# Fused group norm and fire block with a 3x3 convolution by row pairs: the fourth sub-tile computed as the other three, with chunk statistics moved

## The diff under test

Sub-tile 3 is computed as the others: SUM once into the odd bank, `base` on VectorE, then UPPER and LOWER. In VectorE's order, the second low part of the upper band (`low_upper(.., 1)`) comes one step later, after the last odd addition; the statistics of chunk 3's upper piece move from the first step of the next image to the time of the squeezes; chunk 2's and chunk 1's lower statistics come one place later. On ScalarE the two sums over chunk 0's lower piece move from the end of an image into the second step of the next, and the high part of the lower band's squeezed rows (`round_rows(.., 1)`) is made at the end of the image, with its low part on GpSimd.

```diff
--- before.py
+++ after.py
@@ -48,8 +48,6 @@
 
 
     SUM, DIFF, UPPER, LOWER = range(PLANES)
-
-    FOUR = (0, 1, 2)
 
     E1_TILES = [(0, 0), (1, 0), (0, 1), (1, 1), (2, 0), (3, 0), (2, 1), (3, 1)]
 
@@ -334,31 +332,21 @@
                 wait(pe, diff_kept, i * SUBS + s)
                 plane(shared_banks, s // MC, DIFF, s % MC, True, True).then_inc(diff_done, 1)
 
-            def upper_rows(i, s):
-                wait(pe, even_added, i * SUBS + s)
-                plane(even_banks, s // MC, SUM, s % MC, True, False)
-                pe.wait_ge(p_low_done, i * SUBS + s // MC * 2 + 2)
-                plane(even_banks, s // MC, UPPER, s % MC, False, True).then_inc(even_done, 1)
-
-            def lower_rows_sum(i, s):
-                wait(pe, odd_added, i * SUBS + s)
-                plane(odd_banks, s // MC, SUM, s % MC, True, False)
-
-            def lower_rows(i, s):
-                plane(odd_banks, s // MC, LOWER, s % MC, False, True).then_inc(odd_done, 1)
-
             def sum_plane(i, s):
                 wait(pe, odd_added, i * SUBS + s)
                 plane(odd_banks, s // MC, SUM, s % MC, True, True).then_inc(sum_done, 1)
 
             def upper_plane(i, s):
                 pe.wait_ge(p_low_done, i * SUBS + s // MC * 2 + 2)
-
-                pe.wait_ge(e1_relu, i * E1S + SUB_OF_E1.index(s) + 1)
+                if s in SUB_OF_E1:
+
+                    pe.wait_ge(e1_relu, i * E1S + SUB_OF_E1.index(s) + 1)
+                else:
+                    pe.wait_ge(even_added, i * SUBS + s)
                 plane(even_banks, s // MC, UPPER, s % MC, True, True).then_inc(even_done, 1)
 
             def lower_plane(i, s):
-                pe.wait_ge(base_done, 2 * (i * len(FOUR) + FOUR.index(s) + 1))
+                pe.wait_ge(base_done, 2 * (i * SUBS + s + 1))
                 plane(odd_banks, s // MC, LOWER, s % MC, True, True).then_inc(odd_done, 1)
 
             def period(i, has_next, has_second):
@@ -400,9 +388,9 @@
                     for n in range(QUARTERS):
                         squeeze(i + 1, 1 - b, n)
                 diff_plane(i, 3)
-                upper_rows(i, 3)
-                lower_rows_sum(i, 3)
-                lower_rows(i, 3)
+                sum_plane(i, 3)
+                upper_plane(i, 3)
+                lower_plane(i, 3)
 
             def keep_busy(count):
 
@@ -513,7 +501,6 @@
                 round_planes(i, 1, 0)
                 round_planes(i, 1, 1)
                 relu1(i, 1)
-                round_rows(i, 1)
                 relu3(i, 0, 0)
                 if i > 0:
                     store3(i - 1, 3)
@@ -521,12 +508,13 @@
                 relu1(i, 2)
                 relu3(i, 0, 1)
                 keep_diff(i, 1)
-                if i == 0:
-                    for n in range(2):
-                        statistic(1, 1, 1, n)
+                if has_next:
+                    statistic(i + 1, 1 - b, 1, 0)
                 relu1(i, 3)
                 store1(i, b, 0, 0)
                 relu3(i, 1, 0)
+                if has_next:
+                    statistic(i + 1, 1 - b, 1, 1)
 
                 relu1(i, 4)
                 keep_diff(i, 2)
@@ -562,11 +550,9 @@
                     keep_diff(i, 3)
                     round_planes(i + 1, 0, 0)
                     round_planes(i + 1, 0, 1)
+                    round_rows(i + 1, 1)
                 store3(i, 2)
                 relu3(i, 3, 0)
-                if has_second:
-                    statistic(i + 2, b, 1, 0)
-                    statistic(i + 2, b, 1, 1)
                 if not has_next:
                     for h in range(HALVES):
                         act.wait_ge(last_added, h + 1)
@@ -602,6 +588,7 @@
             round_rows(0, 0)
             for group in range(2):
                 round_planes(0, 0, group)
+            round_rows(0, 1)
             images_run(period)
 
         @block.gpsimd
@@ -639,7 +626,6 @@
                     finish3(i - 1, 3, 1)
                 low_lower(i, 0)
                 low_lower(i, 1)
-                s_split_low(i, 1)
                 add1(i, b, 1)
                 finish3(i, 0, 0)
                 add1(i, b, 2)
@@ -655,6 +641,7 @@
                 finish3(i, 2, 1)
                 if has_next:
                     s_split_low(i + 1, 0)
+                    s_split_low(i + 1, 1)
                 finish3(i, 3, 0)
 
             for g in range(BANDS):
@@ -673,6 +660,7 @@
 
             pool.wait_ge(p_low_done, 1)
             s_split_low(0, 0)
+            s_split_low(0, 1)
             images_run(period)
 
         @block.vector
@@ -775,60 +763,49 @@
                 block = stage[(i * SUBS + s) % STAGES][:, :, :]
                 dve.wait_ge(diff_kept, i * SUBS + s + 1)
                 stage_free(i, s)
-                dve.wait_ge(sum_done, i * len(FOUR) + FOUR.index(s) + 1)
+                dve.wait_ge(sum_done, i * SUBS + s + 1)
                 dve.tensor_tensor(of_parity(block, 0), pixels(odd_banks), diff[:, :, :, :],
                                   ALU.add).then_inc(base_done, 1)
                 dve.tensor_tensor(of_parity(block, 1), pixels(odd_banks), diff[:, :, :, :],
                                   ALU.subtract).then_inc(base_done, 1)
 
             def add_even(i, s):
-                block = stage[(i * SUBS + s) % STAGES][:, :, :]
-                if s in FOUR:
-                    dve.wait_ge(base_done, 2 * (i * len(FOUR) + FOUR.index(s)) + 1)
-                    other = of_parity(block, 0)
-                else:
-                    dve.wait_ge(diff_kept, i * SUBS + s + 1)
-                    stage_free(i, s)
-                    other = diff[:, :, :, :]
+                rows_of = of_parity(stage[(i * SUBS + s) % STAGES][:, :, :], 0)
+                dve.wait_ge(base_done, 2 * (i * SUBS + s) + 1)
                 dve.wait_ge(even_done, i * SUBS + s + 1)
-                dve.tensor_tensor(of_parity(block, 0), pixels(even_banks), other, ALU.add).then_inc(even_added, 1)
+                dve.tensor_tensor(rows_of, pixels(even_banks), rows_of, ALU.add).then_inc(even_added, 1)
 
             def add_odd(i, s):
-                block = stage[(i * SUBS + s) % STAGES][:, :, :]
-                if s in FOUR:
-                    dve.wait_ge(base_done, 2 * (i * len(FOUR) + FOUR.index(s)) + 2)
+                rows_of = of_parity(stage[(i * SUBS + s) % STAGES][:, :, :], 1)
+                dve.wait_ge(base_done, 2 * (i * SUBS + s) + 2)
                 dve.wait_ge(odd_done, i * SUBS + s + 1)
-                dve.tensor_tensor(of_parity(block, 1), pixels(odd_banks),
-                                  of_parity(block, 1) if s in FOUR else diff[:, :, :, :],
-                                  ALU.add if s in FOUR else ALU.subtract).then_inc(odd_added, 1)
+                dve.tensor_tensor(rows_of, pixels(odd_banks), rows_of, ALU.add).then_inc(odd_added, 1)
 
             def period(i, has_next, has_second):
                 b = i % 2
-                if has_next:
-                    statistics(i + 1, 1 - b, 0, 1)
                 if i > 0:
                     add_odd(i - 1, 3)
+                low_upper(i, 1)
                 combine(i, 1, 0)
                 combine(i, 1, 1)
-                if has_next:
-                    statistics(i + 1, 1 - b, 0, 3, halves=(0,))
                 base(i, 0)
                 add_even(i, 0)
                 if has_next:
-                    statistics(i + 1, 1 - b, 0, 3, halves=(1,))
-                    statistics(i + 1, 1 - b, 1, 2, halves=(0,))
+                    statistics(i + 1, 1 - b, 0, 1, halves=(0,))
                 add_odd(i, 0)
                 if has_next:
-                    statistics(i + 1, 1 - b, 1, 2, halves=(1,))
-                    statistics(i + 1, 1 - b, 1, 1)
+                    statistics(i + 1, 1 - b, 0, 1, halves=(1,))
+                    statistics(i + 1, 1 - b, 1, 2)
 
                 base(i, 1)
                 add_even(i, 1)
                 if has_next:
+                    statistics(i + 1, 1 - b, 1, 1, halves=(0,))
+                add_odd(i, 1)
+                if has_next:
+                    statistics(i + 1, 1 - b, 1, 1, halves=(1,))
                     pieces_wait(i + 1, 2 * HALVES)
                     channel_statistics((1, 2))
-                add_odd(i, 1)
-                if has_next:
                     statistics(i + 1, 1 - b, 1, 3)
                     pieces_wait(i + 1, 0)
                     channel_sums(i + 1, 1 - b)
@@ -846,17 +823,20 @@
 
                 if has_second:
                     statistics(i + 2, b, 0, 2, True)
+                    statistics(i + 2, b, 0, 3)
                 if has_next:
                     combine(i + 1, 0, 0)
                     combine(i + 1, 0, 1)
+                base(i, 3)
+                add_even(i, 3)
+                if has_next:
                     low_upper(i + 1, 0)
-                    low_upper(i + 1, 1)
-                add_even(i, 3)
                 if not has_next:
```

(9 more changed lines are left out.)

## The program it belongs to

```python
def ref(x):                       # x: 32 x 512 x 56 x 56, fp32
    v = _gn(x)                    # 32 groups of 16 channels, mean and variance over group and pixels
    s = relu(einsum('oc,nchw->nohw', squeeze_w, v) + squeeze_b)      # 512 -> 64 channels
    e1 = relu(einsum('oc,nchw->nohw', expand1x1_w, s) + expand1x1_b) # 64 -> 256
    e3 = relu(conv_general_dilated(s, expand3x3_w, padding=1) + expand3x3_b)  # 64 -> 256, 3x3
    return x + concatenate([e1, e3], axis=1)
```

## Baseline

| what | value |
|---|---|
| time, median of 3 runs | 1506.85 us (1506.84 to 1509.7) |
| the profiled execution's own time | 1507.34 us |
| its span in the profile | 1505.6 us |
| TensorE (PE) busy | 1451.1 us, 96% |
| GpSimd (POOL) busy | 1179.4 us, 78% |
| VectorE (DVE) busy | 1075.6 us, 71% |
| ScalarE (ACT) busy | 1016.8 us, 68% |
| DMA | 414.80 MB, mean 276 GB/s |
| wait of TensorE for `base` (L781) | 28.7 us in 62 waits |
| wait of VectorE for the last squeezed rows (L754 behind L445) | 260.6 us in 31 waits |

### Its profile

The page is one execution under the profiler, slowest core; times in us unless marked ns, Lnnn a source line. Parts: engine busy times, 40 slices in busy tenths (PEclk is TensorE's granted clock), DMA queues, the critical chain, the costliest instruction groups (busy, mean ns, idle before and its releaser), DMA issues.

```text
span 1505.6 us, 34712 instructions
## 1 busy us (share of the span) xinstructions
PE 1451.1 (96%) x14080; PEld 1198.2 (80%) x14080; DVE 1075.6 (71%) x2120; ACT 1016.8 (68%) x1320; POOL 1179.4 (78%) x652
## 2 busy tenths in 40 slices
PE   5999999999999999999999999999999999999997
PEld 2787777887778877778877778877788777788777
DVE  6877667876667876668766678766687766687653
ACT  4667767677666677666777676776666776767754
POOL 3877789777788777797777897777987778977778
PEclk9999999999999999999999999999999999999999
DMA  9578787778877787877788877788777878777834
GB/s 318 205 245 306 295 315 255 257 268 312 309 282 253 258 301 284 325 261 256 258 309 301 303 254 256 281 301 321 267 256 256 307 288 320 257 255 264 318 151 193
DMA packets 140606, 414.80 MB, mean 276 GB/s; under 512 B 8608, under 2 KB 8992, under 8 KB 140448
## 3 DMA queue, kind: packets, MB, share of 16 engines
q1 hardware_dynamic: 70800, 207.05, 41.5%
q10 hardware_dynamic: 69648, 205.54, 34.2%
HBM read 207.03 MB, written 205.52 MB: 274 GB/s over the span
## 4 chain that ended last, share of the span: by engine, by line
PE 66%; DVE 24%; issue 5%; ACT 4%; SPq 1%; DMA 1%; ACTq 0%; DVEq 0%
PE squeeze L273 22%; PE odd L307 19%; PE even L307 11%; DVE pieces L686 9%; PE shared L307 7%; PE shared L326 4%; DVE stage L781 4%; DVE stage L801 4%; DVE stage L779 4%; ACT stage L493 2%; DVE stage L794 2%; ACT diff L470 1%; PE even L326 1%; PE squeeze L291 1%; DMA image<-expand_w_dram 1%
## 5 line engine op out<-in xcount | busy, mean ns | idle before, releaser
L633 POOL TENSOR_TENSOR stage<-stage,image 128x784 f32<-128x784 f32 x255 | 476.7, 1876 | 196.3 <-ACT stage L493 196.3
L625 POOL TENSOR_TENSOR image<-e_kept,image 128x784 f32<-128x784 f32 x256 | 479.9, 1887 | 71.5 <-ACT e_kept L485 71.5
L686 DVE BATCH_NORM_STATS2 pieces<-image 128x6 f32<-128x392 f32 x768 | 377.0, 554 | 9.8 <-DMA image<-x_dram 9.8
L273 PE MATMUL squeeze<-image,wsq 128*64 128x392 f32 x2048 | 343.5, 493 | 0.0
L493 ACT ACTIVATE stage<-stage,biases 128x784 f32<-128x784 f32 x255 | 237.8, 945 | 97.8 <-DVE stage L794 71.8
L307 PE MATMUL odd<-p_high,w_high 64*128 64x398 f32 x1536 | 272.9, 352 | 28.8 <-DVE stage L781 28.7
L273 PEld LDWEIGHTS squeeze<-image,wsq 128*64 128x64 f32 x2048 | 144.4, 137 | 178.1 <-issue 178.1
L307 PE MATMUL odd<-p_high,w_low 64*128 64x398 f32 x1536 | 263.8, 340 | 0.0
L307 PE MATMUL odd<-p_low,w_high 64*128 64x398 f32 x1536 | 263.4, 340 | 0.0
L485 ACT ACTIVATE e_kept<-shared,biases 128x784 f32<-128x784 f32 x160 | 146.5, 916 | 149.8 <-PE shared L326 85.3
L754 DVE TENSOR_TENSOR planes<-rows 128x392 f32<-128x392 f32 x64 | 39.3, 614 | 260.6 <-ACT rows L445 260.6
(11 more groups left out here) (82 smaller groups left out, 2363.2 us busy)
## 6 DMA issues: line engine op xcount, KB each, us to landing
image<-x_dram SPq DMA_DIRECT2D x256, 784.0 KB, 8.4
out_dram<-image ACTq DMA_DIRECT2D x128, 784.0 KB, 8.2
out_dram<-stage ACTq DMA_DIRECT2D x127, 784.0 KB, 8.7
image<-expand_w_dram SPq DMA_DIRECT2D x2, 576.0 KB, 11.2
out_dram<-stage ACTq DMA_DIRECT2D x2, 392.0 KB, 2.7
wsq_raw<-squeeze_w_dram SPq DMA_DIRECT2D x1, 128.0 KB, 12.9
image<-expand_w_dram SPq DMA_DIRECT2D x2, 64.0 KB, 12.7
averager<-group_mean_dram SPq DMA_DIRECT2D x1, 64.0 KB, 9.9
```

Of the source, the lines that this page charges most:

```text
L273: last = pe.matmul(bank[h * S:(h + 1) * S, 0:QC], wsq[:, k, :], images[b][:, k, h, q * QC:(q + 1) * QC], start=k == 0, stop=k == KC - 1)
L625: pool.tensor_tensor(res, e1_kept[j % 2][:, :, :], res, ALU.add).then_inc(e1_out, 1)
L633: pool.tensor_tensor(rows_of, rows_of, x_rows, ALU.add).then_inc(e3_out, 1)
L686: dve.bn_stats(pieces[:, k - 1, 2 * q + h, :], images[b][:, k, h, q * QC:(q + 1) * QC]).then_inc(pieces_done, 1)
```

## Timing with the edit

Change in run time: +11.1%.

| what | before | after |
|---|---|---|
| time, median | 1507.63 us (4 runs) | 1676.03 us (4 runs, 1674.03 to 1676.29) |
| ratio to before, 95% interval | 1 | 1.1112 [1.1092, 1.1131] |
| span of the profiled execution | 1505.6 us | 1671.1 us |
| PE busy | 1451.1 us | 1487.6 us |
| DVE busy | 1075.6 us | 1276.0 us |

The account below looks back on a forecast made before the run. The prediction took TensorE, busy 96% of the span at full clock, to bound the kernel. Per image -1.63 + 0.4 - 0.5 + 0.2, about -1.55 us, over 32 images -50 us, gave 1457 us, range 1447 to 1483.

Parts of the forecast that it names:

- The step that failed: At L781's first two sub-tiles of the next image, TensorE's waits of 0.46 us each shrink to nearly nothing: -0.5 us per image.
- The product's 1.63 us: In sub-tile 3, one of 17 such TensorE products per image is removed: -1.63 us per image.
- the wait of 0.4 us for base in sub-tile 3: In sub-tile 3, LOWER needs both halves of base, while only UPPER covers them: 0.3 to 0.4 us of added wait.
- The norm: In the later steps VectorE gets up to 2 us more work, which may delay the next image's norm: +0.2 us.
- The strongest way to the other side: Chunk 3's upper piece lands late, delaying statistics, combines and base by about 1.5 us; with a still slower landing, 1541 us.
- slower: The outcome that the changed kernel takes longer than before, given a chance of 0.05.

## Review

### Why the prediction was wrong

**The forecast was 1457 us, a gain of about 1.55 us an image; the kernel lost 168 us, 5.3 us an image. The main cause is that VectorE's operations with two SBUF inputs and GpSimd's operations block each other, and that the moves put them at the same time.** ScalarE's two sums had kept GpSimd idle from 684.70 to 686.99 us, while VectorE made the lower band's planes. With the sums gone GpSimd works there without a gap, and the two VectorE operations that make the SUM and DIFF planes (the half combines) take 2.25 and 2.22 us instead of 0.56 each. When GpSimd alone was made to wait until the planes were made, with all work kept, the kernel took 1497.85 us instead of 1676.03. The same sums moved in the kernel before, and nothing else changed, cost it 23.5 us.

One image of each kernel by stretches of TensorE's order, in us. LOWER is the product that waits for base. The squeezes take 10.59 us in each:

| kernel | squeezes' end to the first LOWER | first LOWER to the next squeezes | image |
|---|---|---|---|
| before | 14.87 | 20.34 | 45.8 |
| after | 17.29 | 23.32 | 51.2 |
| after, GpSimd held | 14.06 | 20.69 | 45.34 |

**The step that failed** is the one by which VectorE, with four statistics fewer ahead of its first base, and ScalarE, with no sums ahead of the kept DIFF, would let the wait at the image's first LOWER "shrink to nearly nothing" (a term of -0.5 us). It took the durations of VectorE's operations as fixed. They are not: the two half combines grew by 3.35 us together, and ahead of them the two operations that make the low parts of the upper band's planes by 0.5 and 0.8 us. So the wait went from 0.58 to 3.87 us instead of to zero. The step also counted VectorE's queue wrongly: six statistics operations left the stretch ahead of the first base, not four (1.96 and 1.03 us in the timeline before), but the two halves of sub-tile 3's own base, 0.96 us each, came in. The Trainium skill, "SBUF — State Buffer", section "Who interferes with whom", states the rule: a VectorE instruction with two SBUF inputs contends with a GpSimd instruction that reads SBUF, and one with at most one SBUF input, outside the two-port performance modes, does not. The trace agrees on both: 2.25 us instead of 0.56 for the first kind, 0.96 us unchanged for the additions that take one operand from PSUM, and a mean of 551 ns (554 before) for the statistics, which have one SBUF input.

**What had no term in the sum** is the clock. After 3.87 us without a matmul the granted clock is 0.50 for some 6 us of matmuls, and the 42 matmuls that follow take 2.7 us longer. That is about half of the loss, and it goes with the wait: with GpSimd held until the planes are made the mean clock is 0.998.

**The sum of the loss**, per image: -1.63 (the product) +3.36 (waits for base, 136.2 less 28.7 us over 32) +2.7 (clock) +0.7 (the next image's norm, below) = 5.1 us, of 5.3 measured. The last 0.2 us are not assigned, and that the sum comes so close is partly luck: the same sum for the kernel with GpSimd held, -1.63 + 0.10 + 0.70 = -0.83 us, misses the -0.34 us between the profiled spans (1494.6 and 1505.6 us) by half a microsecond.

**What held.** The product's 1.63 us and the wait of 0.4 us for base in sub-tile 3 (measured 0.41) were right. The norm was expected late by "some tenths", in the sum 0.2 us, and the direction was right: TensorE waits 0.73 us for it (22.7 us in 31 waits, none in the steady part before). VectorE has four statistics operations more between base of sub-tile 1 and base of sub-tile 2; that this is what causes the wait was not tested by itself.

**The strongest way to the other side was the wrong one.** The prediction saw the main risk in a late load of chunk 3's upper piece, with 1541 us, and gave "slower" a chance of 0.05; that VectorE and GpSimd might block each other was not among its risks. VectorE does wait for this load, 3.83 us in the image shown, but then 2.54 us more for the squeezed rows, so that there it costs nothing. With ScalarE's sums put back alone, VectorE waited even longer for loads (186.6 us against 102.3) and the kernel took 1529.44 us.

**The forecast gain would not have come even without the combines' collision.** With GpSimd held, the kernel took 1497.85 us, 10.5 us less than before where 50 were forecast; with five products in sub-tile 3 under the same hold it took 1499.85 us, and the intervals of the two ratios overlap. TensorE's waits for base are 32.0 us with four products and 3.3 with five, and in both it waits over 22 us for the norm. With four products VectorE is busy without a gap from sub-tile 3's base to the next image's: its low parts still take 1.61 and 1.76 us instead of 0.97 beside GpSimd, base begins later, and TensorE waits. That the stretched low parts cause this wait is read from the trace; a kernel that keeps GpSimd away from them as well was not tried. Of the product's 52 us these waits take 28.7; where the other 21 go is open.

### What to carry to other kernels

Before moving work that keeps another engine idle, ask what runs on its neighbours in that idle time. For VectorE and GpSimd the overlap itself has a price: list VectorE's operations with both inputs in SBUF and look whether GpSimd is quiet under each, before and after the move. And when a wait of TensorE may grow to several us (3.05 us were enough here in most images), put the half clock behind it into the sum.

### What was not expected of the hardware

- Between VectorE and GpSimd the blocking is by whole operations in turn: in each of the 32 images both half combines of the lower band, 0.56 us of work each, ended 0.42 or 0.43 us after a GpSimd operation of 1.9 us or more, though GpSimd's next was ready. It shows in the profile as duration (mean 1421 ns against 614 for SUM's), with no idle time, so no list of waits names it.
- In the kernel before with ScalarE's sums moved alone, the one combine that met GpSimd took 2.68 us instead of 0.97, and the kernel 23.5 us, 1.6%, which is what TensorE's waits for base grew by (28.7 to 52.2 us).
- A TensorE wait of 3.87 us was followed by some 6 us of matmuls at half clock (1.2 GHz), which cost 2.7 us more. The granted clock fell to 0.50 with this wait in 31 of the 32 images; in the first, where the wait was 3.23 us, it stayed full. With five products and the moves kept the wait was 3.05 to 3.23 us, and the clock fell in 29 of 32 images and stayed full in three. Where the longest such wait was 1.4 or 1.5 us, the mean clock stayed at 0.997 to 0.998.
